# Storing the high and low parts of queries and keys from two queues instead of one

## What was changed

ScalarE issues the two stores of the high part, and SyncE keeps the one of the low part. ScalarE's program does this for half i - 1 after the first cast of half i and the copy of values behind it; for the last half after its last copy of values. The waits for buffers, the transfers and their destinations stay.

```diff
@@ SyncE
                     heads = slice(m * 8, (m + 1) * 8)
-                    sp.wait_ge(high_ready, NC // 2 * (i + 1))
-                    for row in Q_HIGH if what == "q" else K_HIGH:
-                        sp.dma_start(dst[heads, row * DH:(row + 1) * DH, tokens], parts.high[:, i % 3].bitcast(F32)
-                                     ).then_inc(stored[i % 3], 16)
                     row = Q_LOW if what == "q" else K_LOW
@@ ScalarE
+                def store_high(i):
+                    what, m = units[i // 2]
+                    dst = k.qparts if what == "q" else k.kparts
+                    tokens = slice(i % 2 * N // 2, (i % 2 + 1) * N // 2)
+                    act.wait_ge(high_ready, NC // 2 * (i + 1))
+                    for row in Q_HIGH if what == "q" else K_HIGH:
+                        act.dma_start(dst[m * 8:(m + 1) * 8, row * DH:(row + 1) * DH, tokens], parts.high[:, i % 3].bitcast(F32)
+                                      ).then_inc(stored[i % 3], 16)
+
                 for s in range(CHUNKS):
                     i = s // (NC // 2)
                     if s % (NC // 2) == 0 and i >= 3:
...
                     nc.scalar.copy(parts.high[(slice(None), *place(s))], full[:, s % 2, :]).then_inc(high_ready, 1)
                     if s % 2 == 0 and s:
                         copy_values(s // 2 - 1)
+                        store_high(i - 1)
                 copy_values(CHUNKS // 2 - 1)
+                store_high(HALVES - 1)
```

## The computation

```python
def _L1_xattn_ref(query, key, value, Wq, bq, Wk, bk, Wv, bv, Wo, bo):
    q = proj(query, Wq, bq, Lq)      # y = x @ W.T + b, cut in 16 heads of 16
    k = proj(key, Wk, bk, Lk)
    v = proj(value, Wv, bv, Lk)
    q = apply_rope(q, q_cos, q_sin)  # only in layer 1; not in layers 0 and 2
    k = apply_rope(k, k_cos, k_sin)
    scores = jnp.einsum('bhqd,bhkd->bhqk', q, k) * scale
    attn = jax.nn.softmax(scores, axis=-1)
    ...
x = x + _L1_xattn_ref(_layernorm(x, axis=-1), ctx_1024, ctx_1024, ...)   # x is (4, 512, 256)
```

## Baseline

| | before |
|---|---|
| median of 3 runs | 2941.19 us (2936.08 to 2944.37) |
| the profiled execution, its span | 2945.53 us, 2943.7 us |
| TensorE busy / VectorE / ScalarE / GpSimd | 76% / 61% / 41% / 28% |
| SyncE's queue (q1) | 250.81 MB, 27.0% of 16 engines |
| ScalarE's queue (q10) | 4.92 MB, 0.7% |
| keys and queries, high parts | 48 stores of 512 KB |
| keys and queries, low parts | 24 stores of 512 KB |
| first store issued, layer 0 | 45.25 us |
| loads of attention issued, layer 0 | 110.49 us, on both queues |
| first matmul of attention, layer 0 | 118.11 us, after 34.99 us of idle TensorE |
| the same in layer 1 | 782.89 us, after 26.66 us |

### Its profile

How to read it: one execution, slowest core, us unless ns; L and a number is a source line. 1 busy time by engine, 2 the same in 40 slices (tenths; PEclk the granted TensorE clock), 3 DMA queues, 4 the chain that set the end, 5 groups by cost and what they waited for, 6 DMA issues and landing times. The chain is left out here.

```text
span 2943.7 us, 39760 instructions
## 1 busy us (share of the span) xinstructions
PE 2242.6 (76%) x13814; PEld 1660.3 (56%) x13818; DVE 1797.3 (61%) x3630; ACT 1200.4 (41%) x1701; POOL 824.2 (28%) x691
## 2 busy tenths in 40 slices
PE   6499638985699638989899985799752946809992
PEld 5233328984333327878787864333242945709992
DVE  4389347875589366757575772577352755725663
ACT  2177515642177514444444432366532522304440
POOL 3100243334100213434343432000035245141114
PEclk7599769997699768999999997699876977959996
DMA  4433017733422003222222224322004521124313
GB/s 145 157 95 95 19 58 238 225 122 117 157 70 66 5 15 113 82 86 87 81 87 81 87 96 165 85 58 65 7 6 146 183 57 43 44 90 161 116 51 95
DMA packets 163098, 276.30 MB, mean 94 GB/s; under 512 B 19360, under 2 KB 99641, under 8 KB 162848
## 3 DMA queue, kind: packets, MB, share of 16 engines
q1 hardware_dynamic: 152624, 250.81, 27.0%
q0 software_dynamic: 7680, 18.52, 2.2%
q10 hardware_dynamic: 2640, 4.92, 0.7%
HBM read 206.99 MB, written 67.90 MB: 93 GB/s over the span
## 5 line engine op out<-in xcount | busy, mean ns | idle before, releaser
L830 ACT ACTIVATE att_probs<-att_ST 128x1024 f32<-128x1024 f32 x384 | 378.4, 1023 | 316.9 <-PE att_ST L720 198.9
L76 POOL TENSOR_TENSOR experts_W_low<-experts_raw,experts_W_high 128x768 fp32r<-128x768 f32 x136 | 251.0, 1847 | 437.4 <-ACT experts_W_high L2072 437.4
L813 DVE TENSOR_REDUCE att_M<-att_SA 128x1 f32<-128x512 f32 x512 | 316.5, 682 | 90.8 <-PE att_SA L705 88.7
L705 PE MATMUL att_SA<-att_Ks,att_Qs 48*128 48x512 f32 x768 | 307.3, 549 | 81.0 <-DMA att_Qs<-qparts 35.7
L76 DVE TENSOR_TENSOR experts_hid_low<-experts_full,experts_hid_high 128x512 fp32r<-128x512 f32 x136 | 244.8, 1800 | 105.6 <-ACT experts_hid_high L2077 105.6
L705 PEld LDWEIGHTS att_SA<-att_Ks,att_Qs 48*128 48x128 f32 x768 | 128.1, 205 | 260.6 <-DVE att_M L813 122.1
L76 POOL TENSOR_TENSOR matrices_W_low<-matrices_raw,matrices_W_high 128x2048 fp32r<-128x2048 f32 x29 | 133.8, 4614 | 365.6 <-ACT matrices_W_high L1730 365.6
L81 PE MATMUL experts_Y<-matrices_W_high,experts_hT_high 128*128 128x256 f32 x768 | 226.4, 295 | 1.8 <-DVE experts_hT_low L76 1.8
L83 PE MATMUL experts_Y<-matrices_W_high,experts_hT_low 128*128 128x256 f32 x768 | 214.4, 279 | 0.0
L82 PE MATMUL experts_Y<-matrices_W_low,experts_hT_high 128*128 128x256 f32 x768 | 214.3, 279 | 0.0
L757 PE MATMUL att_O<-att_probs,att_Vg 128*32 128x512 f32 x1536 | 212.0, 625 | 1.6 <-ACT att_probs L830 1.6
(11 more groups left out here) (375 smaller groups left out, 6022.5 us busy)
## 6 DMA issues: line engine op xcount, KB each, us to landing
experts_raw<-in_w_gated SPq DMA_DIRECT2D x136, 384.0 KB
matrices_raw<-in_L_ffn_w SPq DMA_DIRECT2D x32, 1024.0 KB, 6.5
att_Qs<-qparts SPq DMA_DIRECT2D x96, 192.0 KB, 3.7
matrices_raw<-in_L_ffn_W SPq DMA_DIRECT2D x16, 1024.0 KB, 7.0
att_Ks<-kparts SPq DMA_DIRECT2D x72, 200.0 KB
kparts<-proj_parts_high SPq DMA_DIRECT2D x24, 512.0 KB
qparts<-proj_parts_high SPq DMA_DIRECT2D x24, 512.0 KB
matrices_raw<-in_L_ffn_c_fc SPq DMA_DIRECT2D x8, 1024.0 KB, 6.6
```

What stands on the lines that cost most here:

```text
L76: return vector.tensor_tensor(pair.low, full, pair.high.bitcast(F32), ALU.subtract)
L705: nc.tensor.matmul(SA[:, slot, :], Qs[rows, g, j2, qt * P:(qt + 1) * P], Ks[rows, g, j2, :], start=True, stop=True).then_inc(sa_ready, 1)
L813: ins = nc.vector.tensor_reduce(M[:, G % 2, c:c + 1], SA[:, at % RING, :], AX.X, ALU.max)
L830: nc.scalar.activation(probs[:, kt % 2, j2], ST[:, j2], ACT.Exp).then_inc(exp_done, 1)
```

## A guess before measuring

Stores on eight shared DMA engines were taken to bound all three projection phases, 59.6 us each. Later starts of 1.4 + 2.2 + 1.4 = 5 us, some perhaps hidden, gave 4 us more: 2945 us, 8 in 10 between 2937 and 2953.

## Measured

Slower: a run takes 1.8% more time than it did.

The kernel became slower: 2993.61 us median (2980.45 to 3001.47) against 2940.07 us (2936.08 to 2944.37), four runs each. The ratio is 1.0177 with a 95% interval of 1.0138 to 1.0217, some 52 us. The profiled execution of after took 2993.36 us with a span of 2991.5 us, 47.8 us longer than the 2943.7 us of before.

What follows compares the result with a forecast made beforehand.

Steps and rivals of the forecast that it cites:

- The eight engines: Projection phases: a DMA share staying at 0.51 means eight always-busy engines, from 8 heads outermost, the same for both queues.
- a second queue moves no byte faster, and the 59.6 us stay: Each of three projection phases: 12.6 MB of stores at 211 GB/s still take 59.6 us with two queues.
- Later starts: Stores begin 1.4 to 1.5 us later in each projection phase; with layer 1's extra idle, 1.4 + 2.2 + 1.4 = 5 us.
- The term of 0.7 us of idle DMA engines in layer 1: Layer 1: low store through at about 712.9 us, high one issued only at 713.6, so 0.7 us more idle DMA.
- That ScalarE's issues cost little: Projection phases: ScalarE's issues, 1.4 us a pair, delay its second cast per half, mattering little while stores are queued.
- The rival: Projection phases: 211 GB/s limits one queue, or the second gets the other engines; about 2905 us, chance of faster 0.08.
- Slower by over 0.3%: Whole kernel: the outcome slower than the forecast of the same time within 0.3%, given chance 0.12.

## Looking back

### Why the prediction was wrong

- **The direction and the main cause.** The prediction said that the time stays within 0.3%, at 2945 us; it was 2993.6 us, a ratio of 1.0177 (1.0138 to 1.0217). The main cause is that the stores are spread over two queues, which share the same eight DMA engines, and that many of their packets then take longer: 13% of the packets of layer 0 took over 200 ns instead of 159 ns, where with one queue 2% did. With the high stores on the second queue but issued as early as possible, the kernel still took 2980.0 us against 2939.2 us (ratio 1.0142, 1.0111 to 1.0174). With every store on one queue it took 2944.6 us (SyncE's, in the changed order, 1.0027) or 2947.2 us (ScalarE's, with the high parts in the changed order, 1.0029).

- **The eight engines: right.** A DMA share that stood at 0.51 was read as eight engines that are always busy, set by the 8 heads of each store, and the same eight for both queues. With both queues full the share stayed at 0.50 to 0.51. With four heads in a store it fell to 0.26, the rate from 211 to 105 GB/s, and the kernel took 3124.8 us (one run). The Trainium skill says so on its page "DMA: Bandwidth & Descriptors", section "Why a DMA increments its semaphore by 16 and not by 1": a transfer gets the largest number of engines, up to 16, that divides the size of the slowest dimension of both its access patterns, and for these queues they are the lowest-numbered ones. By that rule the stores of 8 and of 4 heads get eight and four engines; the shares of 0.51 and 0.26 agree.

- **The step that failed: "a second queue moves no byte faster, and the 59.6 us stay".** The first half holds, the second does not follow from it. The sum (12.6 MB in each of three phases at 211 GB/s, 59.6 us) took the time that an engine needs for a packet as fixed, and asked only whether the second queue adds engines. With both queues in use the share in full stretches stayed at 0.50 to 0.51 but the rate fell to 170 to 174 GB/s: from 60 to 100 us about one packet in seven took 425 ns on average instead of 159 ns. By the loads behind the stores, the three phases added 20.7, 8.0 and 20.5 us, where 59.6 us had been taken to stay. The profile of the kernel before already had such packets: from 46 to 50 us, with one queue, the share was 0.45 but the rate only 87 GB/s, since 48 of 85 packets took over 200 ns. So the share and the rate did not stand at 0.51 and 210 GB/s from the first half on, and the time of a packet was not fixed. The Trainium skill, on its page "DMA: Bandwidth & Descriptors", section "Issuing engines are not separate DMA queues", says that transfers from different queues run on the same engines and interleave, and that issuing from several only saves the time of issuing. The trace agrees that nothing is gained; here it was not neutral but cost some 20 us in layer 0.

- **The second part of the loss, that the prediction had no term for.** ScalarE refills a buffer once all three stores of an earlier half have landed, and these now land from two queues, slower. In layer 0 one cast waited 12.72 us for that where the longest such wait had been 6.0 us; the next high stores stood behind it in ScalarE's program, and the DMA share fell to 0.34. By the shares, of 20 us that the stretch of layer 0 grew by, about 11 are slower packets and about 9 are engines without work; about 3 of the 9 are at the end of the stretch, where the share of the last 5 us was 0.08 (0.35 before) and no cast waits any more. The second part needs the two queues: in the same late order on one queue the share stayed at 0.51.

- **The terms that it did have.** Later starts were put at 1.4 us in layer 0 and 2.2 us in layer 1, 5 us in all. With one queue in the late order the loads after the stores were issued 1.45 us later in layer 0, as forecast. At layer 1 they were 1.62 us later, so only 0.2 us were added there and not 2.2, and at layer 2 they were 0.8 us earlier than before. The term of 0.7 us of idle DMA engines in layer 1 took the first store to be through after 2.5 us; in that kernel the packets of this store started over 3.9 us, since the first packets of a stretch are slow with one queue too, and the share stood at 0.52 from 714 to 716 us. That kernel took 0.27% more (0.13 to 0.42%), so the sum of these terms was near in size, though not layer by layer, and about a tenth of what happened. That ScalarE's issues cost little held: with all stores issued by ScalarE the ratio was 1.0029.

- **The rival was on the wrong side.** The prediction's strongest other case was a gain, down to 2905 us, if the second queue had its own limit or other engines. No gain of this kind exists, since each queue alone moved 211 GB/s and both together moved no more, and for the most part less. Slower by over 0.3% had been given 0.12.

- **Still open: what inside makes the packets slow.** It is not the second queue's own speed (211 GB/s alone), not the issuing (174 GB/s at 115 to 120 us, with none), not the compute engines (idle in that stretch), and not the distance of 8,192 bytes between rows in DRAM (2985.3 us with rows 10,752 bytes apart, 2939.6 us for the same with one queue, one run each). Nor is it enough that both queues carry stores: with the high stores issued early, the packets of the two queues were mixed half and half from 55 to 65 us of layer 0 and moved at 206 to 208 GB/s, with 8 of 505 over 200 ns. And slow packets need no second queue at the start of a stretch: there 48 of the first 85 were slow on SyncE's queue and 47 of the first 79 on ScalarE's, and after some 8 us with one queue they were nearly gone. With two queues they came back later in the stretch and stayed. Why they do, and which part of the path stalls, was not found out.

### What to carry to other kernels

A queue that is full is not helped by a second one if its transfers use the same DMA engines, and it can lose: here the same stores gave 211 GB/s from either queue alone and in many stretches about 170 from both. Read the DMA share together with GB/s before moving transfers: a constant share of 0.51 with a transfer whose outermost dimension is 8 says that half of the engines do all of the work. What would be worth trying is that dimension and not the queue: the last store of this kernel, with 128 outermost, reached a share of 0.77 and 264 GB/s. No run here tried it for the keys and queries. And look at the whole stretch, its first microseconds too: a low rate at a nearly full share says that the time of a packet is not a constant to compute with. When buffers are freed by transfers on several queues while one of the issuing engines also fills them, a slower landing delays the next issue and can leave the DMA engines without work.

### What the runs showed of the hardware that was not expected

- Stores spread over two queues: in stretches of 40 us in layer 0, 12 to 15% of the 4,096-byte packets took over 200 ns (mean 399 to 449 ns, the longest about 1 us), on both queues, where with one queue at most 1 of over 2,000 did.
- It is not so in every such stretch: from 735 to 755 us of the changed kernel 11 of 1,009 packets were slow, and from 55 to 65 us of the one with early stores 8 of 505, both with packets of the two queues.
- The first 4 us of a stretch of stores are slow with one queue too: 48 of 85 packets over 200 ns, 87 GB/s at a share of 0.45.
- The DMA share alone does not show slow packets: it was 0.50 to 0.51 at 211 GB/s and at 170 GB/s.
- Stores with 4 heads outermost ran at exactly half of the rate of those with 8 (105 against 211 GB/s), although consecutive ones were queued together.
